# First normalisation moved into centred qkv weights of a fused attention and MLP kernel

**Profile.** The page is one execution under the profiler, slowest core; times in us unless marked ns, Lnnn a source line. Parts: engine busy times, 40 slices in busy tenths (PEclk is TensorE's granted clock), DMA queues, the critical chain, the costliest instruction groups (busy, mean ns, idle before and its releaser), DMA issues.

```text
span 923.4 us, 16038 instructions
## 1 busy us (share of the span) xinstructions
PE 902.5 (98%) x5358; PEld 796.0 (86%) x5358; DVE 682.0 (74%) x1695; ACT 537.6 (58%) x963; POOL 266.9 (29%) x255
## 2 busy tenths in 40 slices
PE   6999999999999999999999999999999999999996
PEld 5898989989889888988889888888988889888885
DVE  7878878879896586776867768586685767858666
ACT  4666656565556547384664837647475474845723
POOL 3234221312230314224042340423314143141404
PEclk9999999999999999999999999999999999999999
DMA  8221121111201101101011010110101101010001
GB/s 287 68 77 61 46 92 45 68 69 46 101 37 46 55 15 46 47 23 68 23 45 45 23 68 23 45 45 23 68 23 45 45 23 52 39 45 29 17 23 46
DMA packets 15870, 48.38 MB, mean 52 GB/s; under 512 B 1632, under 2 KB 4576, under 8 KB 15840
## 3 DMA queue, kind: packets, MB, share of 16 engines
q1 hardware_dynamic: 15424, 47.20, 14.5%
q10 hardware_dynamic: 416, 0.80, 0.2%
HBM read 31.21 MB, written 16.78 MB: 52 GB/s over the span
## 4 chain that ended last, share of the span: by engine, by line
PE 91%; DVE 5%; ACT 2%; POOL 1%; DMA 1%; issue 0%; ACTq 0%; POOLq 0%
PE pH L1023 33%; PE pO L1164 13%; PE pO L1203 12%; PE pH L1183 11%; PE pO L1169 6%; PE pT L1015 5%; PE pO L1062 3%; PE pO L1023 3%; PE pT L1087 2%; PE pH L1087 2%; DVE kf L675 1%; DMA qkv_raw<-qkv_w_dram 1%; DVE uT_h L921 1%; DVE uT_l L924 1%; DVE bn L638 0%
## 5 line engine op out<-in xcount | busy, mean ns | idle before, releaser
L244 POOL TENSOR_TENSOR rstd<-veps,half 128x4 f32<-128x4 f32 x63 | 69.3, 1099 | 610.4 <-DVE veps L237 610.4
L881 DVE TENSOR_TENSOR hT_l<-pH,hT_h 128x512 fp32r<-128x512 f32 x128 | 88.4, 690 | 68.9 <-ACT hT_h L562 68.9
L1164 PE MATMUL pO<-w_hl,hT_h 128*128 128x512 f32 x512 | 135.0, 396 | 0.3 <-DVE r L899 0.3
L557 ACT ACTIVATE pH<-pH,b1c 128x512 f32<-128x512 f32 x128 | 84.7, 662 | 61.5 <-PE pH L1023 53.7
L448 ACT ACTIVATE x<-r,nmr,rstd 128x256 f32<-128x256 f32 x64 | 33.3, 591 | 136.6 <-POOL nmr L246 136.6
L1164 PEld LDWEIGHTS pO<-w_hl,hT_h 128*128 128x128 f32 x512 | 92.1, 189 | 18.8 <-DVE r L899 2.9
L595 ACT ACTIVATE u_sb<-pH,cols 128x512 f32<-128x512 f32 x128 | 86.8, 690 | 22.6 <-PE pH L1183 22.6
L924 DVE TENSOR_TENSOR uT_l<-u_sb,uT_h 128x512 fp32r<-128x512 f32 x120 | 83.1, 693 | 4.1
L1023 PE MATMUL pH<-x1T_h,w_h 128*128 128x512 f32 x256 | 80.7, 396 | 0.0
L1183 PE MATMUL pH<-x2T_h,fq 128*128 128x512 f32 x256 | 78.6, 390 | 1.2 <-ACT x2T_h L442 0.7
L1023 PE MATMUL pH<-x1T_h,w_l 128*128 128x512 f32 x256 | 79.1, 390 | 0.0
(11 more groups left out here) (148 smaller groups left out, 1914.5 us busy)
## 6 DMA issues: line engine op xcount, KB each, us to landing
src_sb<-src_dram SPq DMA_DIRECT2D x16, 512.0 KB, 3.3
x_dram<-x_sb SPq DMA_DIRECT2D x16, 512.0 KB, 2.6
x_in<-x_dram SPq DMA_DIRECT2D x16, 512.0 KB, 3.2
r_sb<-src_dram SPq DMA_DIRECT2D x16, 512.0 KB, 3.3
out_dram<-o_sb SPq DMA_DIRECT2D x15, 512.0 KB, 2.7
w_raw<-w_dram SPq DMA_DIRECT2D x2, 1024.0 KB, 8.8
f_raw<-fw_dram SPq DMA_DIRECT2D x2, 1024.0 KB, 8.4
qkv_raw<-qkv_w_dram ACTq DMA_DIRECT2D x1, 768.0 KB, 6.1
```

What stands on the lines that cost most here:

```text
L244: nc.gpsimd.tensor_tensor(rstd[n][:], veps[n][:], half4[:], ALU.pow).then_inc(scale_done[n], 1)
L557: nc.scalar.activation(pH[:, m % 4], pH[:, m % 4], ACT.Gelu, bias=b1c[:, m:m + 1]).then_inc(g_done, 1)
L881: nc.vector.tensor_tensor(hT[1][:, m], pH[:, m % 4], hT[0][:, m].bitcast(F32), ALU.subtract).then_inc(hl_done, 1)
L1164: return nc.tensor.matmul(pO[:, t % 2], hT[0][:, m, t * P:(t + 1) * P], w2_hl[:, m], start=m == 0, stop=m == M - 1)
```

**Timings so far.**

- time, median: 924.99 us
- the profiled execution, its time and its span: 925.43 us, 923.4 us
- TensorE matmuls, VectorE, ScalarE, GpSimd, busy in the span: 902.5, 682.0, 537.6, 266.9 us
- granted clock of TensorE, mean: 0.997
- first three-pass product starts: 14.47 us
- TensorE's longest wait, for the qkv weights at the start: 7.5 us
- eight transposes of xhat in the chain of waits: 0.87 us
- kf, a 128x512 operation of VectorE (L675), mean: 0.687 us
- VectorE's state work of a step (kvm, kvz), from 177.95 to 179.17: 1.22 us
- ternary threshold of one part (L777 and L780), means: 0.476 and 0.752 us
- src_sb transfer, issue to landing, median: 3.3 us

**Reference program.**

```python
def _layer_norm(x, g, b, eps=1e-5):
    mu = jnp.mean(x, axis=-1, keepdims=True)
    var = jnp.var(x, axis=-1, keepdims=True)
    return (x - mu) * jax.lax.rsqrt(var + eps) * g + b

qkv = _layer_norm(src, g1, be1) @ qkv_w + qkv_b       # 256 -> 3 x 256, 16 heads of 16
qf, kf = elu(q) + 1, elu(k) + 1
y = (qf @ (kf.T @ v)) / maximum(qf @ sum(kf), 1e-6)   # per head
x = src + y @ out_w + out_b
h = gelu(_layer_norm(x, g2, be2) @ w1 + b1)           # 256 -> 1024, exact gelu
x = layernorm(src + x + h @ w2 + b2)
h = relu(x @ ternary(W1) + b1)                        # 256 -> 1024
out = layernorm(x + h @ ternary(W2) + b2)
```

**Modification.** The source is also passed in transposed (made on the host as a layout only), so TensorE no longer transposes xhat and ScalarE no longer makes it. The mean is taken out by centring the weights: g1 times the weights minus their mean over the input features. The raw transposed source is split (high on ScalarE, low on GpSimd). The reciprocal deviation multiplies k inside VectorE's k operation and v inside ScalarE's copy, both as a value per partition. For q, where rows lie along the free dimension, the deviations are stored to DRAM (128 partitions of 16 bytes), loaded back to all partitions, and multiplied in by a new operation of VectorE, `q_scale`. The moments of the source move from VectorE to GpSimd. At the start the qkv weights come in two transfers on two queues, 12 matmuls run ahead, the q product comes ahead of k/v, and the split of out_w moves into the first step. In the MLP, the first tile of the down product is read from its bank before the last two tiles of the ternary part's split.

```diff
+            def store_rstd(j, slot):
+                sp.wait_ge(src_rstd_done, j + 1)
+                sp.dma_start(row.rearrange("o (p t) -> p (o t)", p=P), rstd_src[:, slot]).then_inc(s_rstd, 16)
+            def load_wide(j, slot):
+                sp.wait_ge(s_rstd, 16 * (j + 1))
+                sp.dma_start(rstd_wide[:, slot], row.broadcast_to([P, N])).then_inc(s_wide[slot], 16)
...
+            def src_low(j, slot):
+                for c in range(C):
+                    pool.wait_ge(xh_done, 2 * j + c + 1)
+                    nc.gpsimd.tensor_tensor(xT[1][:, slot, c], srcT_sb[:, slot, c], xT[0][:, slot, c].bitcast(F32),
+                                            ALU.subtract).then_inc(xl_done, 1)
...
-                nc.vector.tensor_tensor(k1[:, t], pKV[:, 1 - t % 2, 0:D], row_k1[:], ALU.add).then_inc(k1_done, 1)
+                nc.vector.scalar_tensor_tensor(
+                    out=k1[:, t], in0=pKV[:, 1 - t % 2, 0:D], scalar=rstd_src[:, slot, t:t + 1], in1=row_k1[:],
+                    op0=ALU.mult, op1=ALU.add).then_inc(k1_done, 1)
+
+            def q_scale(i, slot, m):
+                if m == 0:
+                    landed(dve, s_wide, i, slot)
+                dve.wait_ge(q_mm, 2 * i + m + 1)
+                q = pQ[:, m].rearrange("q (t p) -> q t p", t=T)
+                wide = rstd_wide[:, slot].rearrange("q (p t) -> q t p", t=T)
+                nc.vector.tensor_tensor(q, q, wide, ALU.mult).then_inc(qs_done, 1)
...
+                if ahead:
+                    src_stats(i + 2, slot, (0, 1))
                 k_features(i, 1)
+                if ahead:
+                    src_stats(i + 2, slot, (2, 3))
                 if exists(i, 1):
                     split(i - 1, yh_done, yl_done, yT)
...
+                q_scale(i, slot, 0)
+                q_scale(i, slot, 1)
...
                 q_features(i, 0)
-                if ahead:
-                    moments_level(1, dve, n, j)
-                q_features(i, 1)
...
                 kv_state(i)
...
+                q_features(i, 1)
...
-                    split(i + 1, xh_done, xl_done, xT)
...
-            attention_step(0, 0, more_biases, v_bias)
+            attention_step(0, 0, more_biases, v_bias, split_wout)
...
-                else:
-                    pe.wait_ge(xhat_done, T * (i + 1) + T)
-                    transposes(xhat, xTp)
...
                 for m in range(M):

+                    if front and m == M - 2:
+                        mlp_tile(i + 1, 0)
                     dve.wait_ge(u_done, M * i + m + 1)
```

More of the change, by code:

```diff
@@ L52, in exists, with build @@
     return not isinstance(i, int) or i >= back
-def build(nc, src, qkv_w, out_w, w1, w2, fw1, fw2, cols_in, rows_in, const_in, out):
+def build(nc, src, src_t, qkv_w, out_w, w1, w2, fw1, fw2, cols_in, rows_in, const_in, out):
     src_rows = src.rearrange("s (p t) d -> (s p) (t d)", t=T)
     out_rows = out.rearrange("s (p t) d -> (s p) (t d)", t=T)
+    src_cols = src_t.rearrange("s p c n -> (s p) (c n)")
+    rstd_dram = nc.dram_tensor("rstd_dram", (S, N), F32, kind="Internal").ap()
     x_dram = nc.dram_tensor("x_dram", (S * P, T * D), F32, kind="Internal").ap()
@@ L121, in build @@
             srcb = sb(ph, "srcb", [P, 2, T, D])
-            xhat = sb(ph, "xhat", [P, T, D])
-            xT = [sb(ph, f"xT_{k}", [P, C, N], F32R) for k in "hl"]
+            srcT_sb = sb(ph, "srcT_sb", [P, 2, C, N])
+            xT = [sb(ph, f"xT_{k}", [P, 2, C, N], F32R) for k in "hl"]
+            rstd_src = sb(ph, "rstd_src", [P, 2, T])
+            rstd_wide = sb(ph, "rstd_wide", [P, 2, N])
+            inv_d = sb(ph, "inv_d", [P, T])
+            eps4 = sb(ph, "eps4", [P, T])
+            src_dif = sb(ph, "src_dif", [P, T])
+            src_sqr = sb(ph, "src_sqr", [P, T])
+            src_m2 = sb(ph, "src_m2", [P, T])
+            src_var = sb(ph, "src_var", [P, T])
             k1 = sb(ph, "k1", [P, T, D])
@@ L202, in build @@
         HEAD = 6
+        WARM = 12
         def last_bank(t):
@@ L269, in attention_step @@
                     sp.wait_ge(srcb_done, i + 1)
-                    sp.wait_ge(xhat_done, T * i + T)
                     sp.dma_start(src_sb[:, slot], rows_of(src_rows, i + 2)).then_inc(s_src[slot], 16)
+                    sp.wait_ge(xl_done, 2 * (i + 1))
+                    sp.dma_start(srcT_sb[:, slot], rows_of(src_cols, i + 2)).then_inc(s_srcT[slot], 16)
+                if not isinstance(i, int) or i < S - 1:
+                    load_wide(i + 1, 1 - slot)
                 if exists(i, 1):
@@ L275, in attention_step @@
                     sp.dma_start(rows_of(x_dram, i - 1), x_sb[:]).then_inc(s_stored, 16)
+                if more:
+                    store_rstd(i + 2, slot)
+            store_rstd(1, 1)
             attention_step(0, 0, True)
             sp.dma_start(f1_raw[:], fw1.rearrange("(c p) n -> p c n", p=P)).then_inc(s_f1, 16)
-            sp.dma_start(w2_raw[:], w2.rearrange("(m p) n -> p m n", p=P)).then_inc(s_w2, 16)
-            sp.dma_start(f2_raw[:], fw2.rearrange("(m p) n -> p m n", p=P)).then_inc(s_f2, 16)
             sp.dma_start(row_b2[:], rows_in[:, ROW_B2:ROW_B2 + D].broadcast_to([P, D])).then_inc(s_rows, 16)
@@ L284, in _ @@
                 attention_step(i, i % 2, True)
+                if i == 1:
+                    sp.wait_ge(w1_scaled, C)
+                    sp.wait_ge(b1_mm, 2)
+                    sp.dma_start(w2_raw, w2.rearrange("(m p) n -> p m n", p=P)).then_inc(s_w2, 16)
+                if i == 3:
+                    sp.wait_ge(w_lo, 1)
+                    sp.dma_start(f2_raw, fw2.rearrange("(m p) n -> p m n", p=P)).then_inc(s_f2, 16)
             with sp.Fori(FIRST, LAST, 2) as i:
@@ L352, in low_part, with src_scale @@
                 nc.gpsimd.tensor_tensor(parts[1], raw, parts[0].bitcast(F32), ALU.subtract).then_inc(w_lo, 1)
+            def src_low(j, slot):
[3 more added lines that the diff above has]
+                                            ALU.subtract).then_inc(xl_done, 1)
+            def src_scale(j, slot):
+                b = bn[LN_SRC]
+                pool.wait_ge(stats_done[LN_SRC], T * j + T)
+                nc.gpsimd.tensor_tensor(src_dif[:], b[:, :, 1], b[:, :, 4], ALU.subtract).then_inc(src_level, 1)
+                nc.gpsimd.tensor_tensor(src_m2[:], b[:, :, 2], b[:, :, 5], ALU.add).then_inc(src_level, 1)
+                pool.wait_ge(src_level, 7 * j + 1)
+                nc.gpsimd.tensor_tensor(src_dif[:], src_dif[:], half4[:], ALU.mult).then_inc(src_level, 1)
+                pool.wait_ge(src_level, 7 * j + 2)
+                nc.gpsimd.tensor_tensor(src_m2[:], src_m2[:], inv_d[:], ALU.mult).then_inc(src_level, 1)
+                pool.wait_ge(src_level, 7 * j + 3)
+                nc.gpsimd.tensor_tensor(src_sqr[:], src_dif[:], src_dif[:], ALU.mult).then_inc(src_level, 1)
+                pool.wait_ge(src_level, 7 * j + 5)
+                nc.gpsimd.tensor_tensor(src_var[:], src_m2[:], src_sqr[:], ALU.add).then_inc(src_level, 1)
+                pool.wait_ge(src_level, 7 * j + 6)
+                nc.gpsimd.tensor_tensor(src_var[:], src_var[:], eps4[:], ALU.add).then_inc(src_level, 1)
+                pool.wait_ge(src_level, 7 * j + 7)
+                if exists(j, 2):
+                    pool.wait_ge(k1_done, T * (j - 1))
+                    pool.wait_ge(qs_done, 2 * (j - 1))
+                    pool.wait_ge(s_rstd, 16 * (j - 1))
+                nc.gpsimd.tensor_tensor(rstd_src[:, slot], src_var[:], half4[:], ALU.pow).then_inc(src_rstd_done, 1)
@@ L449, in normalise, with src_high, v_tile @@
                                          scale=rstd[n][:, t:t + 1]).then_inc(norm_done[n], 1)
[L451 to L457, removed]
+            def src_high(j, slot):
+                landed(act, s_srcT, j, slot)
+                if exists(j, 2):
+                    act.wait_ge(q_mm, 2 * (j - 1))
+                for c in range(C):
+                    nc.scalar.activation(xT[0][:, slot, c], srcT_sb[:, slot, c], ACT.Copy).then_inc(xh_done, 1)
+            def v_tile(i, slot, t):
                 act.wait_ge(kv_mm, T * i + t + 1)
@@ L509, in _ @@
             nc.scalar.activation(warm[:], minus1[:], ACT.Exp)
[L510 to L520, removed]
+            src_high(0, 0)
+            for n, (c, part) in enumerate(qkv_parts):
+                act.wait_ge(scaled, n + 1)
+                nc.scalar.activation(wqkv[0][:, c, part], w_scaled[:, c * 3 * D:(c + 1) * 3 * D][:, part],
+                                     ACT.Copy).then_inc(w_hi_done, 1)
+            kv_part(0, 0)
+            src_high(1, 1)
             act.wait_ge(bq_done, 2 * C)
             q_part(0)
-            normalise(LN_SRC, 1, src_sb[:, 1], xhat, (2, 3))
-            split(1, xTp, xh_done, xT)
             act.wait_ge(s_f1, 16)
@@ L638, in stats, with src_stats @@
                     nc.vector.bn_stats(bn[n][:, t], source[:, t]).then_inc(stats_done[n], 1)
-            def src_stats(j, slot):
-                src_landed(dve, j, slot)
```

(183 more changed lines are left out.)

102 lines of the change are left out of this document (63 added, 39 removed).

**Estimate beforehand.** The prediction took TensorE as the limit in attention and always busy in the MLP. It summed 925 - 13 (transposes) + 17 (numerators' stall) + 4 (ternary steps) - 2 (start) = 931 us and predicted 930, 80% between 914 and 938.

**After the run.** The edit cost 2.8% of the run time.

The changed kernel takes 951.33 us (median of 4 runs, 949.28 to 951.87) against 925.02 us (4 runs, 924.83 to 926.75): ratio 1.0276, 95% interval 1.0264 to 1.0288, so 26.3 us slower. The profiled execution has a span of 949.3 us.

A forecast was written before the change was run, and what follows sets the result against it.

The forecast's parts named there:

- the wait that the prediction named for the steady attention steps: Attention steps: numerators wait for the second qf, starting at about 180.6 instead of 179.43, a stall of 1.15 us.
- The transposes of xhat are worth 13 us: Attention steps: removing eight transposes saves TensorE 0.87 us per block, 13 us over 15 blocks.
- a longer in-order path on VectorE: Attention steps: statistics, yT split and q multiply delay the second qf; numerators stall 1.15 us, 17 us in the sum.
- two scalings of about 0.69: VectorE's multiply of both halves of q in PSUM, priced at about 0.69 us each, like other 128x512 operations.
- About 0.3 us a step is lost: Steady attention steps: the 1.15 us stall outweighs the 0.87 us won, 4 us lost in all.
- The steps with ternary work: Four steps with ternary work before the second kf: 1.2 us more VectorE work no longer hidden, about 4 us lost.
- I put 2 us of gain on it: Start: first q product some 3 us earlier, but step 1 begins at about the same time; 2 us gained.
- The MLP part is worth nothing: MLP: TensorE is busy all the time, so the early bank release has no stall to remove; no gain.

**Why the prediction was wrong.**

930 us was forecast (914 to 938), 951.33 us was measured, against 925.02 us before. The main cause of the loss is the new multiply of q on VectorE: with it left out and all else kept, the kernel took 922.73 us, 0.9964 of the kernel before. The direction held, and so did the wait that the prediction named for the steady attention steps. What failed is the size of the sum. By stretches, against the kernel before (a step is one sequence, cut at the start of its second numerator product):

| stretch | forecast, us | changed kernel | multiply left out |
|---|---|---|---|
| start to step 0 | -2 | +9.2 | +8.2 |
| steps 1 to 4 | +1.2 | +7.5 | -0.1 |
| steps 5 to 10 | +1.8 | +3.6 | -5.0 |
| steps 11 to 15 | +5.5 | +7.3 | -3.6 |
| MLP and end | 0 | -1.6 | -3.3 |

The forecasts are 0.3 us for each of 15 steps and 4 us for the ternary work. The last stretch holds the end of the trace (from the last transposes of x), whose length differs by 1.2 us between the two runs. The biggest miss is the start, 11 us of some 20; the early steps come next.

- **The transposes of xhat are worth 13 us, since TensorE sets the pace: held.** With the multiply of q left out, the steady attention step took 15.65 us, before 16.46, 0.81 us less for eight transposes.
- **What takes their place is a longer in-order path on VectorE, which ends in the numerators' wait: held, and it is the main cause.** In the changed kernel TensorE waits 25.6 us in 15 places for the second qf (the second half of q's feature map). With the multiply left out it waits 4.0 us in 2 places, and the time falls by 28.6 us, more than the 26.3 us that were lost. Part of the 28.6 comes through TensorE's clock: in steps 11 to 15 the granted clock was 0.96 with the waits and 1.00 with the multiply left out.
- **The price of the multiply, "two scalings of about 0.69": mis-sized.** It measured 1072 ns a piece. I took it from operations of the same shape with unit stride, but here the second operand is read 16 bytes apart. Read with unit stride it took 689 ns and the kernel 941.24 us; so the stride is 10.1 of the 28.6 us. The Trainium skill, page "SBUF — State Buffer", section "Door 1: The DMA port swizzle", says of the memory's 16-byte lines that "each access that crosses to a new line pays a penalty"; with 16 bytes between elements each access is on a new line. The two means agree with it, and they decide: 383 ns more for 512 elements.
- **"About 0.3 us a step is lost": 0.6 measured (17.06 against 16.46 us).** With unit stride the steady step took 16.7 us, which is 0.3 more than before, but that agreement is partly luck. The forecast put 7.58 us between the start of the second kf (k's feature map) and the end of the second qf (173.02 to 180.6; its own terms add up to 180.4); it was 7.13 us with unit stride and 7.51 us with the stride. Against that stand 0.37 us that the sum put at nothing: in the changed kernel the second kf comes 0.16 us later in the step, as v and k now take 0.48 us a tile with their deviation, in place of 0.39 and 0.42, the numerators start 0.14 us after the qf that they wait for, and their first product takes 1.00 us to the start of the second in place of 0.93.
- **The steps with ternary work, "about 4 us" beside the 0.3 of each step: held, but for the stride.** Steps 11 to 14 took 74.7 us together, before 66.1. With the multiply at unit stride they took 70.9 us, so 4.8 us more than before where the sum had 5.2.
- **The start, "I put 2 us of gain on it": wrong sign.** The first q product did begin early (10.09 us), but the second numerators of step 0 came at 38.31 us, before 29.10. I had looked for the danger in the round trip of the deviations; it was in the statistics of sequence 2, which the change puts ahead of the second kf in VectorE's order, while their source transfer is issued only at 21.48 us (13.80 before), just after GpSimd's last read of its buffer ended at 21.45. VectorE idled 4.71 us there. With those statistics moved behind the second qf in step 0, and the load of the first ternary weights put ahead of a store in the queue, step 1 began at 34.82 us, not 39.97, and the kernel took 946.99 us. The rest of the late start, some 5 us, was not run by itself: the load of w1 is issued at 16.03 us (4.08 before), TensorE waits 3.1 us for it, and after its waits TensorE ran at a granted clock of 0.50 from 27 to 32 us and 0.56 from 38 to 43 us (1.00 in the same stretch of the kernel before), which the prediction left out.
- **The early steps: no term of their own.** Steps 2 to 4 took 19.92, 18.54 and 19.05 us, before 16.47, 17.04 and 17.76. VectorE waits 2.2 us for a source transfer ahead of the second kf in step 2. But with the multiply left out, and 1.6 us of that wait still there, these steps took 16.56, 16.82 and 16.78 us: such waits cost time only once the multiply has used up what the path had to spare. How the excess divides between the waits and the clock (0.66 from 75 to 80 us, after a wait of 1.9 us for qf) stays open.
- **The MLP part is worth nothing: wrong.** Alone in the kernel before it gave 921.88 us, 0.9962 (0.9950 to 0.9975), about 3.5 us. I read "busy 280.00 of 280.00" as "never waits". The profile's own note, that ends of matmuls are modelled, should have stopped me, and the weight loads showed the wait: 2.9 us in 14 places for VectorE's read of the bank, none with the early read. The Trainium skill, page "Perfetto Trace Analysis", section "Identifying the Most-Contended Engine", says that matmul busy share isn't a good measure of how close one is to the limit, because pipelined instructions look smaller in the trace; here a step went from 39.00 to 38.78 us with both shown fully busy, which agrees that the share doesn't tell.

What would have made the whole change pay was not run. With the statistics late in all steps and the loads reordered the kernel took 955.02 us: the load of the first ternary weights then stood behind a store that waited for the statistics, and TensorE waited 8.5 us for k in step 1; and in steps 3 and 4 it waited 6.6 us for kf, which VectorE could not finish beside a long GpSimd operation (4.18 us in place of 0.68).

**What to carry to other kernels.**

When work moves off the busiest engine, add up the in-order path of the engine that takes it over, from the last tile it gets to the tile it hands back, and compare it with the time in which the busy engine has other work: here 0.8 us was won and the multiply's 2.04 us put on a path that had 0.76 us to spare (with the multiply left out, the second qf ended at 199.20 and the numerators started at 199.96). Price an operation by a row with the same strides, not only the same shape. And in an in-order engine or queue, never put an operation that needs a fresh transfer ahead of one that somebody waits for: in the first step that cost 4.3 us (951.33 against 946.99 us with the statistics moved and one load reordered).

**What the runs showed of the hardware.**

- A VectorE multiply of 128x512 fp32 elements, from PSUM and SBUF into PSUM, took 689 ns with the SBUF operand at unit stride and 1072 ns with 16 bytes between its elements. An operation of the same size from PSUM and SBUF into SBUF (the residual, x_sb) took 682 ns, so writing to PSUM showed no price.
- A VectorE operation that reads both operands from SBUF was held up while GpSimd worked in SBUF. The first kf of a step (128x512) took 0.68 us in a steady step. It took 3.66 us, ending at 88.70, when a 128x2048 subtraction of GpSimd ran from 83.55 to 88.14 (multiply left out and statistics late), and 2.29 and 2.92 us beside two such subtractions in the kernel before. k, which reads one operand from PSUM, took its usual 0.48 us at 84.64, beside the same subtraction. This was read from the traces and not run by itself.
- In step 0 of the changed kernel the two pairs of kvz operations took 1.03 and 1.15 us while GpSimd's bias add ran from 31.71 to 35.14; in a steady step they take 0.37 and 0.62 us with GpSimd's adds elsewhere.
- A step got 0.22 us shorter with TensorE shown busy for its whole length before and after; the wait that went showed in the rows of the weight loads.
